# A convolution-attention block: the turns of its engines written out in another order

## The chip, the cores and the metric

One core of one Trainium2 chip runs the kernel. The engines are TensorE (PE in the profile; its weight loads are PEld), VectorE (DVE), ScalarE (ACT), GpSimd (POOL) and SyncE (SP, which here only issues transfers). The metric is the device time of one execution in microseconds, the median of the runs shown. A profile is one further execution, with its own time.

## The reference

Four images of 32 x 32 positions with 64 channels. Three parts follow one another, each with its residual:

```
x = x + conv_attention(group_norm(x))       # deformable, 4 groups, 9 taps per group
t = t + self_attention(layer_norm(t))       # 4 heads of 16, 1024 tokens per image
t = t + mixture(layer_norm(t))              # 8 experts, the best 2 of each token
```

In the first part qkv comes from a 1 x 1 product and a 3 x 3 depthwise convolution. From q another convolution gives offsets and a mask. For each position, group and tap the keys and values are read at a fractional place (four neighbours with bilinear weights), a softmax over the 9 taps is formed, and the values are summed by it:

```
out = gather(y0, x0) * (1 - wy) * (1 - wx) + gather(y0, x0 + 1) * (1 - wy) * wx \
    + gather(y0 + 1, x0) * wy * (1 - wx) + gather(y0 + 1, x0 + 1) * wy * wx
attn = softmax(einsum('bgnc,bgckn->bgnk', q, ks)); out = einsum('bgnk,bgckn->bgnc', attn, vs)
```

## The kernel before

The images go through three stages, and the stages of different images are put side by side by hand, in the order in which each engine's program is written. Engines meet only through semaphores.

**First stage** of image b (PE `first_stage`, DVE `statistics`, `split_queries`, `query_tokens`, `positions`; ACT `normalise`, `deviation`, `keep_images`, `mask_exp`, `table_half`). The image is normalised, qkv is built with 3 x 27 bf16 products for each of four banks (L633), the keys and values are transposed into a table of neighbourhoods in device memory (two transfers by SP), and the offsets give for each of 8 tiles of 128 positions the rows to fetch (`idx`), the weights `cw` and the mask.

**Sampling** of tile t (DVE `attend`; 32 tiles in all). POOL fetches neighbourhoods with one indirect transfer per tap and group (L338): 36 for a tile of image 0, 32 for the other images. There are two buffers of neighbourhoods, `nbr`, and two lists of rows, `slot`. `attend` ends with `fill(h, t + 2)` (L1072), which copies the rows of the tile after next into the list just used; only then may POOL start that tile. In the middle of `attend` ACT computes an exponential (`softmax_exp`, L467), and DVE waits for it.

**Hat products** (`whole_taps` on PE, `whole` on DVE and ACT). In images 1 to 3 the last tap of each group is not fetched but computed: piecewise linear hats of the places, times the keys and values of the whole image. Each image has four of these, numbered n = 4 (b - 1) + 0..3. They use the banks PA to PE and the buffers of the attention (`qs`, `probs`, `osum`).

**Attention and experts** of image c (`project`, `stacks`, `attention`, `mixture` on PE; `project`, `stacks`, `maxima`, `route`, `experts` on DVE; `project`, `stacks`, `later_stacks`, `head`, `finish` on ACT). For each of the 4 heads PE forms the scores once for the row maxima (`scores`, 16 products, read by `maxima`), puts the maxima back in as rows (`maxima_row`), and forms them again transposed in two units of 8 products, whose exponentials ACT takes (L524). The scores of head h + 1 lie between the 16 products of head h, by the list `SCORE_STEPS`. `keep_awake(n)` issues n products whose result nobody reads.

A function `turn(b, first, second, third)` on ACT and DVE writes one turn: the 8 samplings of image b, between them the first stages and hat products of images `first` and `second`, and the attention of image `third`. The calls are `turn(0, first=1, second=2)`, `turn(1, first=3, third=0)`, a loop over c = 1, 2 with `turn(c + 1, third=c)` (on ACT written out), and `turn(None, third=3)`. In turn 1 attention starts four tiles in, in turns 2 and 3 two tiles in. PE has no turns: its order is first stages 0 to 2 with the hat products of images 1 and 2, `project(0)`, `first_stage(3)`, `whole_taps(3)`, the attention of image 0, and a loop over images 1 to 3. On ACT the softmax of a tile comes after all the rest of its place in the turn: after the whole of `keep_images` at places 1 and 5, and after both units of a head.

At the start ACT, PE and DVE wait for the constants and for POOL's eleven fills (`zeroed`), and DVE alone builds the convolution weights: the taps product (L969), its three bf16 parts, and the bias rows (L977 to L985).

## Time and profile before

| | us |
|---|---|
| median of 3 runs (lowest, highest) | 1658.85 (1656.04, 1662.89) |
| the profiled execution's own time | 1661.34 |
| its span | 1659.5 |
| PE, DVE, POOL, ACT busy | 994.6, 1023.1, 1019.2, 433.2 |
| mean granted clock of TensorE (1 is 2.4 GHz) | 0.744 |

The span is the time between the first and the last record of the profiled execution; its own time is 1.84 us more. An engine's busy time is the sum of its instructions without waits. For POOL it is almost only the issue of gathers. A share of the span says little here, as the stretches have different limits: the start has no gathers, and the last 185 us have none either.

### The profile page before, as it was taken

Reading aid. Unit: us, or ns where it says so; the run is one execution under the profiler, and the core shown is the slowest. Engines: PE = TensorE matmul, PEld = TensorE weight load, DVE = VectorE, ACT = ScalarE, POOL = GpSimd, SP = SyncE. Lnnn points to the kernel's source line nnn. Section 1 sums busy time; section 2 is a strip of 40 time slices with the busy share of each in tenths; the row PEclk is TensorE's granted clock in tenths of the full one; section 3 lists DMA queues with packets and bytes.
Section 4 is the critical chain, followed back from the end, with each engine's and each line's share of the span. In section 5 each row is a group of like instructions: output and inputs, shape, how many; then the busy total and the mean of one; then the engine's idle time right before and its main releaser. Section 6 shows DMA issues by size and latency. Waiting matters only on the chain.

```text
span 1659.5 us, 14596 instructions
## 1 busy us (share of the span) xinstructions
PE 994.6 (60%) x4636; PEld 442.4 (27%) x4636; DVE 1023.1 (62%) x1349; ACT 433.2 (26%) x699; POOL 1019.2 (61%) x1071
## 2 busy tenths in 40 slices
PE   2866476758748687555766455750346448307877
PEld 1524242344324542211133211120122113103213
DVE  4335567356662865677577777576447774955637
ACT  2422221323113231323412233310113223004451
POOL 2067777777776577357777777777777777740000
PEclk9977687868679697767875767865556778558797
DMA  3123122132222222111212111222211221210000
GB/s 139 40 69 116 53 59 60 51 115 56 59 57 75 68 62 57 28 43 53 55 50 58 53 54 55 56 56 60 54 52 52 56 55 52 63 30 0 0 0 6
DMA packets 69879, 90.43 MB, mean 54 GB/s; under 512 B 46400, under 2 KB 47424, under 8 KB 69568
## 3 DMA queue, kind: packets, MB, share of 16 engines
q0 software_dynamic: 33792, 69.27, 15.1%
q1 hardware_dynamic: 10880, 17.31, 3.0%
q10 hardware_dynamic: 25152, 3.15, 1.2%
q8 instruction: 30, 0.49, 0.1%
q14 instruction: 25, 0.20, 0.0%
HBM read 76.56 MB, written 13.11 MB: 54 GB/s over the span
## 4 chain that ended last, share of the span: by engine, by line
PE 35%; DVE 30%; POOL 18%; issue 11%; ACT 5%; DMA 1%; DVEq 0%; POOLq 0%; ACTq 0%
POOL arena L338 18%; DVE arena L1115 5%; PE PA L811 4%; PE PA L720 4%; DVE arena L1092 3%; DVE arena L1095 3%; PE PB L832 3%; PE PC L861 3%; DVE arena L1113 3%; DVE arena L1066 3%; PE PA L633 2%; DVE pmax L1171 2%; PE PC L633 2%; PE PB L734 2%; PE PD L708 1%
## 5 line engine op out<-in xcount | busy, mean ns | idle before, releaser
L338 POOL DMA_INDIRECT arena<-neighbourhoods,arena x1056 | 1007.5, 954 | 454.7 <-issue 393.3
L811 PE MATMUL PA<-arena 96*128 96x512 bf16 x256 | 111.5, 456 | 190.6 <-DVE pmax L1171 163.4
L1171 DVE TENSOR_REDUCE pmax<-PA 128x1 f32<-128x512 f32 x256 | 167.4, 688 | 79.9 <-PE PA L811 79.2
L524 ACT ACTIVATE arena<-PC 128x512 f32<-128x512 f32 x256 | 146.6, 596 | 204.0 <-PE PC L861 202.5
L1092 DVE TENSOR_TENSOR arena<-arena,desk 128x2304 f32<-128x2304 f32 x32 | 81.7, 2554 | 101.8 <-DMA arena<-neighbourhoods,arena 84.2
L861 PE MATMUL PC<-arena 99*128 99x512 bf16 x256 | 111.8, 458 | 32.6 <-ACT arena L524 25.7
L1115 DVE TENSOR_REDUCE arena<-arena 128x64 f32<-128x2304 f32 x32 | 128.1, 4002 | 1.1
L595 PE MATMUL PA<-const,arena 128*64 128x128 f32 (+1 forms) x128 | 24.4, 355 | 163.8 <-DVEq L1272 129.1
L1066 DVE TENSOR_TENSOR arena<-PA,arena 128x1024 f32<-128x1024 f32 x48 | 58.8, 1224 | 84.7 <-PE PC L720 70.5
L811 PEld LDWEIGHTS PA<-arena 96*128 96x128 bf16 x256 | 24.9, 101 | 302.6 <-issue 298.7
L467 ACT ACTIVATE arena<-arena 128x36 f32<-128x36 f32 x32 | 7.4, 233 | 350.7 <-DVE arena L1102 350.7
L720 PE MATMUL PA<-arena 32*128 32x512 f32 x192 | 67.4, 784 | 32.0 <-DVE arena L1066 26.4
L832 PE MATMUL PB<-arena 128*32 128x512 f32 x512 | 81.2, 716 | 6.8 <-ACT ov L518 6.2
L607 PE MATMUL PE<-sel,ident 128*128 128x512 bf16 x308 | 83.0, 424 | 0.0
L1113 DVE TENSOR_TENSOR arena<-arena,desk 128x2304 f32<-128x2304 f32 x32 | 81.7, 2553 | 1.3
L1095 DVE TENSOR_REDUCE arena<-arena 128x144 f32<-128x2304 f32 x32 | 81.7, 2553 | 1.1
L633 PE MATMUL PC<-arena,wparts 128*128 128x512 bf16 x216 | 57.1, 427 | 34.0 <-DVE arena L952 22.6
L1191 DVE RECIPROCAL arena<-PA 128x512 f32<-128x512 f32 x8 | 26.8, 3354 | 67.2 <-PE PA L878 67.2
L720 PE MATMUL PC<-arena 32*128 32x512 f32 x192 | 67.4, 783 | 0.0
L708 PE MATMUL PD<-const,arena 128*128 128x128 f32 x192 | 38.7, 364 | 47.3 <-ACT arena L434 43.1
L595 PEld LDWEIGHTS PA<-const,arena 128*64 128x64 f32 (+1 forms) x128 | 17.8, 155 | 174.6 <-issue 173.3
L734 PE MATMUL PB<-arena 128*32 128x512 f32 x384 | 57.2, 671 | 9.3 <-DVE arena L1066 9.3
(239 smaller groups left out, 1585.0 us busy)
## 6 DMA issues: line engine op xcount, KB each, us to landing
arena<-neighbourhoods,arena POOLq DMA_INDIRECT x1056
neighbourhoods<-arena SPq DMA_DIRECT2D x8, 1280.0 KB, 5.6
arena<-taps_in SPq DMA_DIRECT2D x1, 2768.0 KB, 11.8
whole_entries<-arena ACTq DMA_DIRECT2D x12, 128.0 KB, 2.3
arena<-whole_entries ACTq DMA_DIRECT2D x24, 64.0 KB, 2.4
const<-consts_in SPq DMA_DIRECT2D x1, 1084.0 KB, 9.3
y_out<-arena SPq DMA_DIRECT2D x4, 256.0 KB, 2.6
arena<-select_in SPq DMA_DIRECT2D x1, 768.0 KB, 13.1
```

What stands on the lines that cost most here:

```text
L338: pool.indirect_dma_start(out=nbr[:, h, j, :], out_offset=None, in_=tables[b], in_offset=bass.IndirectOffsetOnAxis(ap=slot[:, h, j:j + 1], ...
L524: act.activation(PT[:, (u * T + m) % RING, :], t_bank[m % 2], ACT.Exp).then_inc(s["probs_ready"], 1)
L633: pe.matmul(bank, w[:, k, m0:m0 + P], xparts[i // 2][:, 16 * hf + ky:16 * hf + ky + 16, kx:kx + W], start=(k == 0 and i == 0), stop=False)
L720: last = pe.matmul(bank[:, 512 * (r % 2):512 * (r % 2) + 512], pick[rows, P * q:P * q + P], y_hat[n % 2][rows, 512 * hf:512 * hf + 512], s ...
L811: pe.matmul(s_bank[i % 2], qs[0:KS, q:q + P], ks[0:KS, k:k + 512], start=True, stop=True)\
L832: last = pe.matmul(pv_bank[q:q + 32, :], vslot[:, m, u // 2, :], PT[:, (u * T + m) % RING, :], start=(m < 4), stop=(m >= 4))
L861: pe.matmul(t_bank[m % 2], ks[0:KS + 3, k:k + P], qs[0:KS + 3, q:q + 512], start=True, stop=True)\
L1092: ch.link(V.tensor_tensor(prod.rearrange("p (g j c) -> p g j c", g=G, c=HC), keys, qdesk.unsqueeze(2).to_broadcast([P, G, 4 * K2, HC]), AL ...
L1095: ch.link(V.tensor_reduce(kd[:, :, :].rearrange("p j k -> p (j k)"), prod.rearrange("p (j c) -> p j c", c=HC), AX.X, ALU.add))
L1113: ch.link(V.tensor_tensor(pv, vals, wdesk.rearrange("p j k -> p (j k)").unsqueeze(2) .to_broadcast([P, 4 * GK, HC]), ALU.mult))
L1115: ch.link(V.tensor_reduce(otok[:, tile, :].rearrange("p (g c) -> p g c", g=G), prod.rearrange("p (g j c) -> p g c j", g=G, c=HC), AX.X, AL ...
L1171: V.tensor_reduce(pmax[:, i:i + 1], s_bank[i % 2], AX.X, ALU.max).then_inc(s["max_ready"], 1)
```

## The change

- ACT and DVE: `turn` is replaced by `turn0` to `turn3` and `tail`, each written out. All of image 1's first stage now comes ahead of the first sampling; the parts of images 2 and 3 stand between samplings, on ACT with `keep_images` split into `keep_queries` and `keep_values`. Image 3's hat products (`whole` 8 to 11) move from turn 1 to the end of turn 2, on PE behind `mixture(1)`.
- In turns 1 to 3 the scores of head h + 1 are formed in one go ahead of head h's two units (`apart=True`); DVE takes the maxima of head h + 1 before a sampling, and copies their row (`keep_row`) after it. ACT puts a tile's softmax between the two units of a head. In the tail the old interleaving stays (`apart=False`).
- `keep_awake` issues its products only for image 3.
- The turning of kv (64 products) and its copy move from the first stage into the hat products; `places` and `pick` get a buffer of their own, and `pick` is written for each image.
- Start: ACT normalises image 0 as soon as it has landed; PE no longer waits for the fills; POOL computes the taps product, the bias rows and `inside`. `positions` writes the rows to fetch ahead of the weights.
- The loops over turns and images on DVE and PE are written out.

```diff
+            pool.wait_ge(s["loaded_d"], 16)
+            by_tap = lambda a: a.rearrange("p (k m) -> p k m", m=M)
+            pool.tensor_tensor(by_tap(wt), by_tap(start_of("dw")), start_of("wqkv").unsqueeze(1).to_broadcast([P, K2, M]),
+                               ALU.mult).then_inc(s["taps_ready"], 1)
+            wb, left, b1, b2 = spare[0:96, 0:M], spare[0:96, M:2 * M], spare16[0:96, 0:M], spare16[0:96, M:2 * M]
+            chp = Chain(pool, s["steps0p"], 0)
+            chp.link(pool.tensor_tensor(wb, start_of("bias"), start_of("bias_dw"), ALU.mult))
...
+            pool.tensor_copy(wbias[0:32, :], wb[0:32]).then_inc(s["wbias_ready"], 1)
...
+            pool.tensor_copy(inside[:, :], start_of("inside")).then_inc(s["inside_ready"], 1)
...
         @block.scalar
         def _(act):
             act.wait_ge(s["loaded"], 16)
-            act.wait_ge(s["loaded_c"], 16)
-            act.wait_ge(s["zeroed"], 11)
...
             def whole(n):
 
                 if n % NW == 0:
+                    act.wait_ge(s["kv_turned"], n // NW + 1)
+                    act.activation(kv_tokens, PC[:, :].rearrange("p (i c) -> p i c", i=T), ACT.Copy)\
+                        .then_inc(s["kv_tokens_kept"], 1)
...
+            def unit(c, u):
+                for m in range(T):
+                    act.wait_ge(s["scoresT_ready"], c * (UNITS * T) + u * T + m + 1)
+                    act.activation(PT[:, (u * T + m) % RING, :], t_bank[m % 2], ACT.Exp).then_inc(s["probs_ready"], 1)
+                if u:
+                    keep_products(c, u - 1)
...
+            def heads(c, t):
+
+                later_stacks(c)
+                for h in range(NH):
+                    unit(c, 2 * h)
+                    sampling(t + h)
+                    unit(c, 2 * h + 1)
+
+            def turn0():
+                normalise(1)
+                deviation(1)
+                keep_queries(1)
+                keep_values(1)
+                mask_exp(1)
+                table_half(1, 1)
+                sampling(0)
+                for t in (1, 2):
+                    whole(2 * t - 2)
+                    whole(2 * t - 1)
+                    sampling(t)
+                normalise(2)
+                deviation(2)
+                sampling(3)
+                keep_queries(2)
+                keep_values(2)
+                table_half(2, 1)
+                sampling(4)
+                mask_exp(2)
+                for t in (5, 6):
+                    whole(NW + 2 * t - 10)
+                    whole(NW + 2 * t - 9)
+                    sampling(t)
+                sampling(7)
+
+            def turn1():
+                project(0)
+                normalise(3)
+                deviation(3)
+                sampling(8)
+                keep_queries(3)
+                keep_values(3)
+                table_half(3, 1)
+                sampling(9)
+                mask_exp(3)
+                hold(act, s["places_ready"], 3, s["act_mark"])
+                stacks(0)
+                heads(0, 10)
+                finish(0)
+                sampling(14)
+                sampling(15)
+
+            def turn2():
+                project(1)
+                stacks(1)
+                sampling(16)
+                heads(1, 17)
+                finish(1)
+                sampling(21)
+                for t in (22, 23):
+                    whole(2 * NW + 2 * t - 44)
+                    whole(2 * NW + 2 * t - 43)
+                    sampling(t)
+
+            def turn3():
+                project(2)
+                stacks(2)
+                sampling(24)
+                heads(2, 25)
+                finish(2)
+                for t in (29, 30, 31):
+                    sampling(t)
+
+            def tail():
+                project(3)
+                stacks(3)
+                later_stacks(3)
+                for u in range(UNITS):
+                    unit(3, u)
+                finish(3)
 
             act.sem_inc(s["probs_ready"], 2)
-            first_steps[0](0)
+            normalise(0)
+            act.wait_ge(s["loaded_c"], 16)
+            act.wait_ge(s["zeroed"], 11)
+            deviation(0)
 
             act.wait_ge(s["wfirst_ready"], 1)
             act.activation(wparts[2][64:], wparts[0][64:], ACT.Copy).then_inc(s["wfirst_kept"], 1)
...
-            def keep_awake(n):
-
-                for _ in range(n):
+            def keep_awake(c, n):
+
+                for _ in range(n if c == B - 1 else 0):
                     pe.matmul(PE[:, :], ident16[:, :], sel[:, 0:512], start=True, stop=True)
...
-                if b:
-                    for i in range(T):
-                        for y in range(4):
-                            last = pe.matmul(PC[32 * y:32 * y + 32, i * P:i * P + P], kvin[:, 4 * i + y, :], ident,
-                                             start=True, stop=True)
-                    last.then_inc(s["kv_turned"], 1)
...
             def whole_taps(b):
 
                 first = (b - 1) * NW
+                for i in range(T):
+                    for y in range(4):
+                        last = pe.matmul(PC[32 * y:32 * y + 32, i * P:i * P + P], kvin[:, 4 * i + y, :], ident,
+                                         start=True, stop=True)
+                last.then_inc(s["kv_turned"], 1)
                 pe.wait_ge(s["places_ready"], b)
-                pe.wait_ge(s["pick_ready"], 4)
+                pe.wait_ge(s["pick_ready"], 4 * b)
 
...
+                pe.wait_ge(s["kv_tokens_kept"], b)
...
+                        if apart and h < NH - 1:
+                            for i in range(2 * T):
+                                scores(c, h + 1, i)
                     for m in range(T):
-                        if h < NH - 1:
+                        if not apart and h < NH - 1:
                             for i in (SCORE_STEPS + [()] * 3)[hf * T + m]:
                                 scores(c, h + 1, i)
...
-                    if hf and h < NH - 1:
-                        maxima_row(c, h + 1)
+                        if h < NH - 1 and (hf, m) == ((0, 3) if apart else (1, T - 1)):
+                            maxima_row(c, h + 1)
...
-            whole_taps(3)
             for part in (stacks, attention, mixture):
                 part(0)
-            with pe.Fori(1, B) as c:
-                for part in (project, stacks, attention, mixture):
-                    part(c)
+            for part in (project, stacks, attention, mixture):
+                part(1)
+            whole_taps(3)
+            for part in (project, stacks, attention, mixture):
+                part(2)
+            project(3)
+            stacks(3)
+            attention(3, apart=False)
...
-                ch.link(V.tensor_tensor(by_tap(wt), by_tap(start_of("dw")), start_of("wqkv").unsqueeze(1).to_broadcast([P, K2, M]), ALU.mult))
+                dve.wait_ge(s["taps_ready"], 1)
...
-                V.tensor_tensor(flat[2][0:64], wleft[0:64], flat[1][0:64], ALU.subtract).then_inc(s["steps0"], 1)
...
-                V.tensor_copy(inside[:, :], start_of("inside"))
...
+                V.tensor_tensor(flat[2][0:64], wleft[0:64], flat[1][0:64], ALU.subtract).then_inc(s["wthird_ready"], 1)
...
+                ch.link(V.scalar_tensor_tensor(idx[:, bass.ds(b * T, T), :], flo[:, :, :, 0], float(TW * G), rowi[:],
+                                               ALU.mult, ALU.add))
+                if isinstance(b, int) and b == 0:
+                    for h in range(2):
+                        V.tensor_copy(slot[:, h, :], idx[:, h, :]).then_inc(s["slot_ready"], 1)
...
+                if b:
+                    V.tensor_copy(places, pos[:, :, K2 - 1::K2, :]).then_inc(s["places_ready"], 1)
+                    for r in range(4):
+                        rows = slice(32 * r, 32 * r + 32)
+                        V.tensor_copy(pick[rows, :].rearrange("p (y x) -> p y x", x=W),
+                                      cst("fold")[rows, 8 * r:8 * r + 8].unsqueeze(2).to_broadcast([32, 8, W]))\
+                            .then_inc(s["pick_ready"], 1)
...
+            def keep_row(c, h):
+
+                dve.wait_ge(s["rows_ready"], c * NH + h + 1)
                 V.tensor_scalar(qs[KS:KS + 3, h * N:h * N + N], PA[KS:KS + 3, :], 1.0, None, ALU.mult)\
                     .then_inc(s["row_kept"], 1)
...
+            def heads(c, b, t):
+
+                maxima(c, 0)
+                keep_row(c, 0)
+                for h in range(NH):
+                    if h < NH - 1:
+                        maxima(c, h + 1)
+                    attend(b, t + h)
+                    if h < NH - 1:
+                        keep_row(c, h + 1)
+
...
+            def turn0():
+                ch = Chain(dve, s["steps1"], S1)
+                statistics(1, ch)
+                split_queries(1, ch)
+                query_tokens(1, ch)
+                positions(1, ch)
+                attend(0, 0)
+                for t in (1, 2):
+                    whole(2 * t - 2)
+                    whole(2 * t - 1)
+                    attend(0, t)
+                ch = Chain(dve, s["steps1"], 2 * S1 + 1)
+                statistics(2, ch)
+                attend(0, 3)
+                split_queries(2, ch)
+                attend(0, 4)
+                query_tokens(2, ch)
+                positions(2, ch)
+                for t in (5, 6):
+                    whole(NW + 2 * t - 10)
+                    whole(NW + 2 * t - 9)
+                    attend(0, t)
+                attend(0, 7)
+                dve.sem_inc(s["stage2_done"], 1)
+
+            def turn1():
+                project(0)
+                ch = Chain(dve, s["steps1"], 3 * S1 + 2)
+                statistics(3, ch)
+                attend(1, 0)
+                split_queries(3, ch)
+                attend(1, 1)
+                query_tokens(3, ch)
+                positions(3, ch)
+                stacks(0)
+                heads(0, 1, 2)
+                routed = route(0)
+                attend(1, 6)
+                experts(0, *routed)
+                attend(1, 7)
+                dve.sem_inc(s["stage2_done"], 1)
+
+            def turn2():
+                project(1)
+                stacks(1)
+                attend(2, 0)
+                heads(1, 2, 1)
+                routed = route(1)
+                attend(2, 5)
+                experts(1, *routed)
+                for t in (6, 7):
+                    whole(2 * NW + 2 * t - 12)
+                    whole(2 * NW + 2 * t - 11)
+                    attend(2, t)
+                dve.sem_inc(s["stage2_done"], 1)
+
+            def turn3():
+                project(2)
+                stacks(2)
+                attend(3, 0)
+                heads(2, 3, 1)
+                routed = route(2)
+                attend(3, 5)
+                experts(2, *routed)
+                attend(3, 6)
+                attend(3, 7)
+                dve.sem_inc(s["stage2_done"], 1)
+
+            def tail():
+                project(3)
+                stacks(3)
+                for h in range(NH):
+                    maxima(3, h)
+                    keep_row(3, h)
+                routed = route(3)
+                experts(3, *routed)
 
             ch = Chain(dve, s["steps1"], 0)
             statistics(0, ch)
+            dve.wait_ge(s["zeroed"], 11)
             convolution_weights()
             filter_parts()
 
+            split_queries(0, ch)
```

## Rows read from the trace of the kernel before

**Rows 1.** List of groups by line: busy us, mean ns; idle before, releasers.
```profile
L338 POOL DMA_INDIRECT arena<-neighbourhoods,arena x1056 | 1007.5, 954 | 454.7 <-issue 393.3 <-DVE arena L1072 61.5
```

**Rows 2.** Timeline of POOL: start, duration, instruction, idle before it and its releaser.
```profile
87.35 1.09 POOL L338 DMA_INDIRECT arena<-neighbourhoods,arena  x1 [74.95 <-issue]
...
450.88 0.94 POOL L338 DMA_INDIRECT arena<-neighbourhoods,arena  x1 [0.30 <-issue]
...
553.55 0.95 POOL L338 DMA_INDIRECT arena<-neighbourhoods,arena  x1 [22.16 <-DVE arena L1072]
...
696.28 0.94 POOL L338 DMA_INDIRECT arena<-neighbourhoods,arena  x1 [22.21 <-DVE arena L1072]
...
746.69 0.94 POOL L338 DMA_INDIRECT arena<-neighbourhoods,arena  x1 [10.77 <-DVE arena L1072]
...
870.75 0.94 POOL L338 DMA_INDIRECT arena<-neighbourhoods,arena  x1 [3.40 <-DVE arena L1072]
...
1473.74 0.94 POOL L338 DMA_INDIRECT arena<-neighbourhoods,arena  x1 [0.30 <-issue]
```

**Rows 3.** Timeline of the start, of SP, POOL, ACT, DVE and PE.
```profile
1.69 4.03 SPq L290 DMA_DIRECT2D const<-consts_in  x1
5.76 0.43 SPq L291 DMA_DIRECT2D arena<-taps_in  x1
...
4.75 1.19 POOL L315 MEMSET arena<- 128x1320 f32 x1
...
12.58 1.28 ACT L352 ACT_TABLE_LOAD   x1 [12.58 <-POOL arena L326]
...
27.53 2.56 DVE L969 TENSOR_TENSOR arena<-arena 128x2304 f32<-128x2304 f32 x1
...
35.50 2.55 DVE L975 TENSOR_TENSOR wparts<-arena,wparts 64x2304 bf16<-64x2304 f32 x1
...
41.20 0.39 PE L637 MATMUL PC<-inside,wbias 96*128 96x512 bf16 x1 [0.73 <-DVE wbias L985]
```

**Rows 4.** DMA issues of the start: count, KB, us from issue to landing.
```profile
arena<-taps_in SPq DMA_DIRECT2D x1, 2768.0 KB, 11.8
...
const<-consts_in SPq DMA_DIRECT2D x1, 1084.0 KB, 9.3
```

**Rows 5.** Stretches (length; busy of PE, PEld, DVE, ACT, POOL; clock): projection 0, first stage 3.
```profile
478.20:501.32 23.12, 9.58 (x47) 6.43 (x48) 10.58 (x22) 7.44 (x10) 17.49 (x19) 0.65 0.18 51
501.32:544.42 43.10, 41.25 (x257) 21.55 (x258) 9.01 (x10) 13.61 (x21) 23.06 (x24) 0.96 0.24 71
552.66:562.20 9.54, 5.78 (x25) 5.14 (x26) 9.14 (x21) 3.06 (x7) 6.82 (x7) 0.50 0.38 127
```

**Rows 6.** Stretches: projection and stacks 3; stacks 3; stacks 2.
```profile
1491.48:1520.24 28.76, 21.08 (x90) 11.77 (x90) 10.11 (x13) 11.84 (x13) 0.00 (x0) 0.83 0.00 0
1504.20:1520.24 16.04, 12.00 (x45) 5.83 (x43) 6.12 (x5) 8.70 (x9) 0.00 (x0) 0.87 0.00 0
1201.50:1220.85 19.35, 16.95 (x42) 8.83 (x42) 13.86 (x13) 8.68 (x10) 15.01 (x15) 0.57 0.18 50
```

**Rows 7.** Stretches: maxima 0 with its row; five maxima of head 2.
```profile
695.41:712.00 16.59, 11.65 (x46) 5.52 (x46) 12.49 (x23) 6.47 (x12) 12.07 (x13) 0.81 0.17 48
...
755.28:758.47 3.19, 2.69 (x16) 0.73 (x14) 3.19 (x5) 2.64 (x5) 2.43 (x3) 1.00 0.20 53
```

**Rows 8.** Stretches of image 0: two units; last unit to routing's end; experts.
```profile
806.75:823.46 16.71, 13.93 (x42) 2.02 (x42) 8.03 (x8) 9.15 (x19) 12.75 (x14) 0.64 0.20 54
823.46:854.80 31.34, 26.80 (x122) 13.31 (x123) 16.26 (x31) 6.96 (x11) 24.03 (x25) 0.92 0.20 54
869.88:882.89 13.01, 4.28 (x7) 1.66 (x8) 12.85 (x12) 0.00 (x0) 9.39 (x10) 0.50 0.14 45
```

**Rows 9.** Stretches of image 1: first hats and pair of products; second pair.
```profile
186.73:229.93 43.20, 37.18 (x216) 21.56 (x216) 26.51 (x25) 16.19 (x23) 32.53 (x36) 0.83 0.21 56
244.90:275.27 30.37, 25.49 (x128) 7.41 (x128) 18.77 (x17) 2.17 (x4) 23.05 (x25) 0.77 0.23 58
```

205 lines of the change are left out of this document (64 added, 141 removed).

## The prediction

> **What bounds the kernel now.** I read the list of costliest groups first. The reader is to see that the busiest-looking engines (DVE, PE, POOL, 60 to 62% each) are not alike: POOL's 1056 gathers are one long stream. Of the 454.7 us that POOL idled before a gather, 61.5 waited for DVE's slot copy (L1072), and the rest is put down to issue [rows 1]. Of that rest 75.0 is the start, before the first gather [rows 2]; 318 remain, 0.30 for each gather. So a gather costs 0.954 + 0.301 = 1.255 us whatever the other engines do: 40.2 us for a tile of 32, about 45.4 for a tile of image 0 (eight from 87.35 to 450.88).
>
> The POOL timeline comes next. The span falls into three: 87.4 us until the first gather; 1387.3 us of gathers, until 1474.7; and 184.8 us after the last one, in which image 3 is attended to alone. The profiled execution took 1661.3 us, 1.8 more than its span and 2.5 more than the median 1658.85 of the runs; I sum against the span and correct at the end.
>
> In the middle part POOL stands still only where DVE has not released a slot in time. Four of these stalls are long: 22.16, 22.21, 10.77 and 3.40 us ahead of tiles 10, 13, 14 and 17, together 58.5 [rows 2]. All lie in or right after turn 1, which holds image 3's first stage and hat products and image 0's attention. The other 24 tiles of images 1 to 3 and all of image 0 run at POOL's pace, with slack. The rule of the ring is this: tile t+2 may be gathered when tile t is sampled. DVE then stays ahead as long as the sampling of tile t ends before the gathers of tile t+1 do. I call these moments E(t) and G(t).
>
> **Part 1, the start.** Before, ACT's first work waited for POOL's last fill until 12.58, though x was there, and DVE did the taps (2.56) and seven bias steps. The third weight part ended at 38.05 and the bias matmul ran at 41.20 [rows 3]. After, PE needs the constants, which land at 1.69 + 9.3 = 11.0 [rows 3, 4], and ACT's table load and two copies fit before that; so the whole normalising chain moves up by about 4.0, and DVE's weights would start at 23.5 instead of 27.53. POOL's taps product starts when the taps land, 5.76 + 11.8 = 17.6 [rows 3, 4]. Its length on POOL is not in the trace: not under DVE's 2.56, and three passes at the 1.19 us for 1320 elements of a POOL fill give 6.2. I take 5, nearer the POOL row: 22.6, just covered by the statistics; at 6.2 it adds 0.3. DVE then saves the 2.6 of the product, and the bias steps (about 3.1, from 38.05 to 41.15) run on POOL beside it. The first bank is then ended by the third weight part and not by the bias: 41.6 becomes 34.0, and everything behind it up to the first table is one unchanged chain. Gain 7.6; bounds 4 (only the wait for the fills is won) and 9. The first gather is then at 79.7.
>
> Of the product's length, the Trainium skill ("GPSIMD Engine Reference", 4.1 Engine selection) says elementwise work with two inputs belongs on VectorE, GPSIMD being about half as fast. An estimate from its 4497 ns for 2048 elements is 5.1 us here. By it the product would end at 22.7, still inside the statistics, so the rule's loss is paid beside other work; no run here shows it yet.
>
> **Part 2, turn 0.** The first stages are moved, not shortened. Each issue on PE, ACT and SP's two table transfers stays; only kv's 64 turning matmuls leave the first stage for the start of the hat products. The hat pair of a tile costs DVE 43.2 us with the first hats and 30.4 once they run [rows 9], the sampling itself 14.9, and a tile is allowed 45.4. Laid out from 78, where DVE ends image 0's positions: statistics about 10 (less than half of the 23.1 of [rows 5]), convolutions to offsets 43.1, positions and copies 11 make 142, so E(0) = 157; the hat pair, with 5 of its first hats beside this sampling, ends at 195, E(1) = 210 against G(2) = 79.7 + 3 x 45.4 = 215.9, and E(2) = 255 against G(3) = 261. Image 2's positions follow tile 4, whose sampling ends 16.8 (part 3) behind G(4) = 306.7: 323.5 + 11 + 43.2 + 2 + 14.9 gives E(5) = 395 against G(6) = 397.5, and E(6) = 440 against 443. I take no stall here; one of 1 to 4 us at tile 8 is possible. So G(7) = 450.9 - 0.3 - 7.6 = 443.0.
>
> **Part 3, turn 1.** From the last gather's end to PE's next projection, which needs that tile sampled, is 1491.48 - 1474.68 = 16.8 us [rows 2, 6]: a sampling costs at least this behind its gathers. E(7) = 459.8. Projection and statistics of image 3 take 23.1 until the convolutions, and 43.1 more until ACT gets to the softmax [rows 5]; the second table half, now ahead of it, is some 8 more (an estimate: five copies between transposes). So tile 9's softmax comes at 534 and E(9) = 542, near the 540 that its gathers allow. Then one long chunk stands before tile 10: positions 9.5 [rows 5], stacks 19.4 (the slower of two, as PE has been idle) [rows 6], maxima 0 with its row 16.6, and maxima 1 without products between: five took 3.19, so 16 take 10.2, with the small steps 12.3 [rows 7]. Sum 57.8; with the sampling E(10) = 614.7. G(11) would be 443.3 + 4 x 40.2 = 604.0: a stall of 10.8. The four long stalls, 58.5, go. After that a head costs DVE 1.2 + 12.3 + 14.9 = 28.4 under 40.2, and E(15) again follows its gathers.
>
> **Part 4, turns 2 and 3.** Image 3's hat products now stand in turn 2. Projection and stacks are 28.8, at PE's lower level 3.3 more [rows 6], and fit before tile 16. From G(20): softmax of tile 20 at 8.8; one unit left on ACT (half of 16.7), then 31.3 to the end of routing [rows 8]: 48.5. Sampling of tile 21: 63.4. Experts 13.0 [rows 8], the turned tokens 1, hats and first pair 43.2 [rows 9]: 120.6, and tile 22 is sampled at 135.5. G(23) is at 120.6: stall 14.9. The second pair and sampling end at 180.8 against G(24) = 175.7: stall 5.1. Projection, stacks and sampling (32.1 + 14.9) end at 227.8 against 221.0: stall 6.8. Two maxima, a row and sampling (28.9 + 14.9) end at 271.6 against 268.0: stall 3.6. Then heads cost 28.4 and POOL leads again. These four are new: 30.4.
>
> Leaving the warming matmuls out of turns 1 to 3 I cost at nothing: they fill PE's waits, and these stretches already count PE at its lower level. From below, 1 to 2 us per routing can be won, as 26 of them stand ahead of the products. Loops written out cost nothing that the trace shows. The part after the last gather keeps its order and its 184.8.
>
> **Sum.** -7.6 (start) - 58.5 (old stalls) + 10.8 + 30.4 (new ones) = -24.9: span 1634.6, profiled 1636.4, and against the median 1658.85 - 24.9 = 1634. With stalls between 20 and 55 this is 1614 to 1648.
>
> **Rivals.** A, the new stalls stay hidden: the gathers run through, and the time is 1634 - 41 = 1593. For it: each is small against the chunk that makes it. Against it: DVE's turn 2 holds some 330 us of work and waits in a budget of 322. Chance 0.12.
>
> B, the hat products are slower where they now stand. Their PE share was read at a clock of 0.77 to 0.83 [rows 9], and after routing PE is idle. At the lower level (1.2 of 2.4 GHz) PE's 25.5 busy us of 30.4 would be about 39, so 10 more for each pair: stalls 25 and 15 for 14.9 and 5.1, and the total 1634 + 20 = 1654, no change. It is also what the Trainium skill's rule says ("TensorE: Matmul & The Clock Gate", Part 1): an array that has been idle runs at half its clock, and the matmuls left out were what kept it busy. The trace agrees in part: 0.57 in the stacks of turn 3, but the warmers were there too [rows 6]. Chance 0.17.
>
> C, slower: the heads. ACT does a tile's softmax between two units, so a head is 13.5 + 0.5 + 2 units long where the second unit can't overlap sampling. At 8.4 us a unit [rows 8] that is 30.8, under POOL's 40.2. It decides from 13.1 us a unit: at 14.5, in eleven tiles, 31 us are added, 1665. For it: scores now have a time of their own instead of lying between products. Against it: 8.4 was read at a clock of 0.64, and at half the full clock it is 10.8. Chance 0.13.
>
> The forecast itself has 0.58. About 0.5% can be told from no change here, 8 us: faster is forecast and A, 0.70; same is B, 0.17; slower is C, 0.13. The range 1600 to 1662 takes in most of B and of A's side and leaves out C and A's end.
>
> **What would show it.** First gather near 79.7, and POOL's first elementwise product ending before DVE's first weight cast. Waits of L338 for L1072 of about 41 us, in tile 12 and tiles 24 to 27, none at tiles 10, 13, 14. Hat pairs of image 3 near 43 and 30; heads under 40; 185 from the last gather to the end. It is wrong if the gathers still stall early in turn 1, if a stall stands inside turn 0, or if tiles 13 to 22 don't follow at 40.2.

## The result and the profile after

Over 20 runs of each, the changed kernel takes 1652.57 us (1648.84 to 1656.79) and the kernel before 1660.75 us: a ratio of 0.9956, 95% interval 0.9943 to 0.9969. It is faster by about 8 us where 25 were forecast, and 1634 stands 18.6 below the time. The time lies in the range, and the sign is right; the size is not.

In the profiled execution the span goes from 1659.5 to 1650.5. The page's group of the gathers answers to [rows 1]:

```profile
span 1650.5 us, 13176 instructions
...
POOL 7077777777777766777777777765666777740000
PEclk9987887878659567765565766588565765557797
...
L358 POOL DMA_INDIRECT arena<-neighbourhoods,arena x1056 | 1008.4, 955 | 421.3 <-issue 367.3
```

The gathers still run from the third slice to the 36th, and PE's granted clock (tenths of full speed) is 5 or 6 in many of the slices in between. In the list of groups by line the rest of the idle time is named: 54.0 us before gathers ended with DVE's slot copy, against 61.5 before. So nearly as much waiting is left as there was. The timeline of POOL (start, duration, instruction, idle before and what ended it) tells where it now lies, and answers to [rows 2]:

```profile
85.22 1.15 POOL L358 DMA_INDIRECT arena<-neighbourhoods,arena  x1 [48.84 <-issue]
...
623.78 0.95 POOL L358 DMA_INDIRECT arena<-neighbourhoods,arena  x1 [13.30 <-DVE arena L1146]
...
1126.02 0.95 POOL L358 DMA_INDIRECT arena<-neighbourhoods,arena  x1 [19.65 <-DVE arena L1146]
...
1171.70 0.94 POOL L358 DMA_INDIRECT arena<-neighbourhoods,arena  x1 [6.04 <-DVE arena L1146]
...
1220.90 0.94 POOL L358 DMA_INDIRECT arena<-neighbourhoods,arena  x1 [7.66 <-DVE arena L1146]
...
1266.36 0.94 POOL L358 DMA_INDIRECT arena<-neighbourhoods,arena  x1 [5.83 <-DVE arena L1146]
...
1465.13 0.94 POOL L358 DMA_INDIRECT arena<-neighbourhoods,arena  x1 [0.30 <-issue]
```

The old stalls ahead of tiles 10, 13, 14 and 17 are gone. The new ones stand at exactly the five places forecast, tiles 12 and 24 to 27, but they add up to 52.5 us and not 41.2. The first gather has moved up by 2.1 us and not by 7.6. The last one ends at 1466.07 instead of 1474.68, and the part behind it is 184.4 for 184.8.

So two terms were mis-sized: the start by 5.5 us, the stalls by 11.3. Where each was lost shows in two more views. First, the start (timeline of DVE, ACT, POOL and PE, answering to [rows 3]):

```profile
16.81 1.28 ACT L375 ACT_TABLE_LOAD   x1 [5.81 <-DVE small L1017]
17.74 5.04 POOL L332 TENSOR_TENSOR arena<-arena 128x2304 f32<-128x2304 f32 x1 [5.34 <-DMA arena<-taps_in]
...
21.27 2.59 DVE L1029 SCALAR_TENSOR_TENSOR arena<-arena 64x1024 f32<-64x1024 f32 x1 [1.20 <-ACT arena L379]
...
24.51 0.39 POOL L337 CAST arena<-arena 96x256 bf16<-96x256 f32 x1
...
27.99 2.63 DVE L1050 SCALAR_TENSOR_TENSOR arena<-arena,wparts 128x2304 f32<-128x2304 f32 x1
...
28.27 2.61 POOL L340 CAST wbias<-arena 32x256 bf16<-32x256 f32 x1
...
32.12 2.62 DVE L1053 TENSOR_TENSOR wparts<-arena,wparts 64x2304 bf16<-64x2304 f32 x1
...
36.84 0.38 PE L712 MATMUL PC<-inside,wbias 96*128 96x512 bf16 x1
```

In the kernel before, ACT's table load for Sqrt (the first of these two lines) and DVE's difference of 64x1024 were:

```profile
15.04 1.28 ACT L357 ACT_TABLE_LOAD   x1
23.93 1.22 DVE L949 SCALAR_TENSOR_TENSOR arena<-arena 64x1024 f32<-64x1024 f32 x1 [1.20 <-ACT arena L361]
```

The difference took 1.22 and takes 2.59, while POOL multiplies beside it; the table is now loaded behind a wait; and the bias matmul, which ends the first bank, ends at 37.22, where 34.0 was forecast. Second, the stretches (length; busy us of PE, PEld, DVE, ACT and POOL; granted clock, DMA share, GB/s): the long chunk ahead of tile 10, the three routings, and projection with stacks ahead of tile 24.

```profile
546.10:607.90 61.80, 40.05 (x108) 16.57 (x109) 40.39 (x75) 16.70 (x26) 47.17 (x49) 0.58 0.19 52
...
719.80:755.00 35.20, 19.45 (x71) 11.32 (x72) 16.50 (x33) 7.41 (x12) 26.76 (x28) 0.69 0.22 55
1001.80:1038.70 36.90, 21.15 (x71) 11.58 (x72) 16.50 (x33) 7.42 (x12) 28.13 (x29) 0.64 0.21 53
1362.30:1399.70 37.40, 22.43 (x71) 12.47 (x72) 16.50 (x33) 7.49 (x12) 28.38 (x30) 0.59 0.21 55
...
1170.70:1205.00 34.30, 21.51 (x64) 13.63 (x64) 10.31 (x16) 13.12 (x14) 25.68 (x26) 0.51 0.19 49
```

DVE is busy for 16.5 of some 36 us in a routing: it waits for short matmuls, one step after another, and their clock is 0.59 to 0.69 where [rows 8] had 0.92.

### The profile page after: what moved, and what is told of

Read it like the earlier page. It is cut to its first block, busy times and chain, and to the rows that moved or that the text cites. A ratio compares the mean times of both kernels' runs of the same rounds, so it can differ in the third digit from the quotient of the medians.

```text
span 1650.5 us, 13176 instructions
## 1 busy us (share of the span) xinstructions
PE 1018.7 (62%) x4405; PEld 438.0 (27%) x4405; DVE 1023.8 (62%) x1348; ACT 430.0 (26%) x699; POOL 1038.2 (63%) x1080
## 3 DMA queue, kind: packets, MB, share of 16 engines
q0 software_dynamic: 33792, 69.27, 15.8%
## 4 chain that ended last, share of the span: by engine, by line
PE 26%; POOL 25%; DVE 25%; issue 17%; ACT 5%; DMA 1%; ACTq 0%; POOLq 0%; SPq 0%; DVEq 0%
POOL arena L358 25%; DVE arena L1189 4%; PE PA L884 3%; DVE pmax L1245 3%; DVE arena L1187 2%; DVE arena L1166 2%; DVE arena L1169 2%; PE PB L905 2%; DVE arena L1268 2%; PE PC L707 2%; PE PC L937 1%; PE PA L707 1%; PE PA L670 1%; PE PA L792 1%; DVE arena L1140 1%
## 5 line engine op out<-in xcount | busy, mean ns | idle before, releaser
L543 ACT ACTIVATE arena<-PC 128x512 f32<-128x512 f32 x256 | 142.7, 596 | 255.5 <-PE PC L937 254.1
L884 PE MATMUL PA<-arena 96*128 96x512 bf16 x256 | 129.7, 530 | 97.6 <-DVE pmax L1245 55.4
L670 PE MATMUL PA<-const,arena 128*64 128x128 f32 (+1 forms) x128 | 27.8, 392 | 196.3 <-DVEq L1393 63.2
L905 PE MATMUL PB<-arena 128*32 128x512 f32 x512 | 89.0, 782 | 6.7 <-ACT ov L538 5.5
L937 PEld LDWEIGHTS PC<-arena 99*128 99x128 bf16 x256 | 23.0, 103 | 212.4 <-issue 209.8
L707 PE MATMUL PC<-arena,wparts 128*128 128x512 bf16 x216 | 58.0, 432 | 34.6 <-DVE arena L1032 22.6
L806 PE MATMUL PB<-arena 128*32 128x512 f32 x384 | 57.2, 671 | 9.2 <-DVE arena L1140 9.2
L1140 DVE TENSOR_TENSOR arena<-PC,arena 128x1024 f32<-128x1024 f32 x48 | 58.3, 1214 | 0.1
```

The costliest lines, as they stand in the source:

```text
L543: act.activation(PT[:, (u * T + m) % RING, :], t_bank[m % 2], ACT.Exp).then_inc(s["probs_ready"], 1)
L884: pe.matmul(s_bank[i % 2], qs[0:KS, q:q + P], ks[0:KS, k:k + 512], start=True, stop=True)\
L905: last = pe.matmul(pv_bank[q:q + 32, :], vslot[:, m, u // 2, :], PT[:, (u * T + m) % RING, :], start=(m < 4), stop=(m >= 4))
L937: pe.matmul(t_bank[m % 2], ks[0:KS + 3, k:k + P], qs[0:KS + 3, q:q + 512], start=True, stop=True)\
L1140: V.tensor_tensor(weights[i % 2][:, 2 * pair:2 * pair + 2, :], bank[:, :].rearrange("p (c n) -> p c n", c=2), across, ALU.mult)\
```

## The experiments

The theories: (1) the warming matmuls (those of `keep_awake`) left out of images 0 to 2 were worth something, because the stretches between DVE's steps are now run at a lower clock; (2) POOL's elementwise work at the start stands in DVE's way; (3) the ring of two slots alone makes the stalls, so the same work in another order has none. Kernels timed together share their runs of the kernel before, and ratios are to that. e1 to e4 are one group, e5, e6, e7 and e9 the next, e10 and e11 a third. The kernel before took 1666.67, 1663.90 and 1663.68 us in them, against 1660.75 beside the changed kernel, which is in none of the three. So a kernel is best compared with another of its own group.

### e1_awake: warming matmuls for every image

```diff
-                for _ in range(n if c == B - 1 else 0):
+                for _ in range(n):
```

> The changed kernel with the warming matmuls given back to images 0 to 2. Theory 1 (leaving them out lets PE fall to its lower level, and that lengthened the stretches that make the stalls): the routing chunks before tiles 14, 21 and 29, which took 35.2, 36.9 and 37.4 us, go back to about 32 to 33; project and stacks before tiles 16 and 24 (34.4, 34.3) lose 2; POOL's waits for slots fall from 54 to about 43, and the time by 8 to 11 us, to a ratio of about 0.990 to the kernel before. Rival (the stretches are long for another reason, or the warmers stand in the way of the work behind them): chunks within 1 us of the changed kernel, time within 3 us of it, ratio about 0.995. If the warmers cost more than they give, routing is longer by 1 to 3 us each.

Measured: 1640.72 us, ratio 0.9843 (0.9811 to 0.9875). In the same group e3_table, which has the stalls of the changed kernel, took 1653.16: 12.4 us more. The stretches that answer to those above:

```profile
545.90:604.30 58.40, 40.93 (x121) 17.31 (x121) 40.54 (x74) 16.89 (x26) 44.68 (x46) 0.65 0.19 51
...
716.30:749.80 33.50, 28.48 (x122) 13.58 (x123) 16.46 (x33) 7.45 (x12) 25.66 (x26) 0.86 0.20 53
1000.00:1033.30 33.30, 28.27 (x122) 13.55 (x123) 16.46 (x33) 7.46 (x12) 25.49 (x26) 0.86 0.20 54
1353.70:1387.60 33.90, 28.88 (x123) 13.78 (x124) 16.50 (x33) 7.42 (x12) 25.72 (x27) 0.85 0.23 55
...
1165.70:1196.40 30.70, 24.16 (x90) 13.71 (x90) 10.34 (x15) 13.13 (x14) 22.78 (x23) 0.74 0.19 49
```

PE's clock in the routings is back at 0.86, and they take 33.5, 33.3 and 33.9 us; projection and stacks 30.7 for 34.3; the chunk ahead of tile 10 58.4 for 61.8. DVE and ACT are busy for the same time in each, so what was won is waiting for PE. The stalls are 11.3 ahead of tile 12 and 15.8, 6.1, 4.9 and 5.6 ahead of tiles 24 to 27: 43.7, which is within 2.5 of the forecast's 41.2. Theory 1 holds. In the four traces of the changed order without the warming matmuls (the changed kernel, e2, e3 and e5) the stalls sum to 50.2 to 53.2, in the two with them (e1 and e10) to 43.7 and 44.0: 6 to 9.5 us. Between the traces of e3_table and e1_awake lie 10.8 us: 9.5 of stalls, 1.6 at the first gather and 2.1 in the tail, less 2.4 by which the gathers between were longer. Neither the first gather nor the tail is touched by the warming matmuls of images 0 to 2.

### e11_route: warming matmuls of the routing alone

```diff
-            def keep_awake(c, n):
+            def keep_awake(c, n, always=False):
...
-                for _ in range(n if c == B - 1 else 0):
+                for _ in range(n if c == B - 1 or always else 0):
...
-                keep_awake(c, 26)
+                keep_awake(c, 26, True)
...
-                keep_awake(c, 22)
+                keep_awake(c, 22, True)
```

> The changed kernel with only the warming matmuls of the routing part (26 and 22) given back to images 0 to 2; projection, stacks and the transposes ahead of the router stay without. Theory 1 in its parts: the three routing chunks go from 35.2, 36.9 and 37.4 to about 33.5 each, projection and stacks ahead of tiles 16 and 24 stay at 34.4 and 34.3. Of the three only the routing of image 1, ahead of tile 21, has a stall behind it: the one at tile 24 falls from 19.7 to about 16, those at tiles 12, 25, 26 and 27 stay, the sum goes from 52.5 to about 49, and the time by 3 to 4 us. Rival (routing was the whole of e1_awake's gain): sum 44, time 9 us less than the changed kernel's.

Measured: 1649.24 us, ratio 0.9916 (0.9886 to 0.9946), 9 us more than e10_terms, which is of the same group, has all the warming matmuls, and has its first gather no earlier (83.22, here 83.12). The routings are 34.1, 33.1 and 32.2 us; projection and stacks stay at 34.4 and 34.3. The stalls at the five places are 12.6, 15.6, 8.4, 7.7 and 6.4, in all 50.6. A sixth, of 2.3, stands ahead of tile 8. The edit can't have made it, as it first acts behind that tile; the changed kernel had only 0.7 us to spare there. So the larger part of e1's gain came from projection and stacks, which have a stall behind them twice. Tile 26 shows it best: 7.6 to 7.7 in the five traces of this order without warming matmuls in that stretch, 4.8 and 4.9 in the two with them. At tile 12 it is 12.6 to 15.1 against 11.3. Routing's warming has one stall behind it (tile 24), and how much of that is routing is not shown: the chunk of hat products ahead of tile 22, which this edit doesn't touch, took 52.4 to 56.5 us in the traces of the changed order, and e2_bias, e3_table and e5_start, without warming matmuls, had stalls of 15.6, 16.8 and 15.4 there as well.

### e3_table: the table for Sqrt loaded early

```diff
             normalise(0)
+            act.activation(small[:, 120:121], xt[:, 0, 0:1], ACT.Sqrt, scale=0.0).then_inc(s["act_mark"], 1)
             act.wait_ge(s["loaded_c"], 16)
```

> The changed kernel with one small Sqrt on ACT (of a scratch column) ahead of its waits for the constants and fills, so that the table for Sqrt is loaded while ACT waits. Theory: the load of 1.28 us now stands behind the wait for DVE's variance (it began at 16.81), so DVE's reciprocal moves from 18.34 to about 16.9 and the normalised image with it, 1.4 us earlier. DVE's weights wait for POOL's product at 22.8 in any case, so of these 1.4 at most what stood between 22.8 and the first cast at 26.24 can be won: the cast at about 24.8, the first gather at about 83.8. Rival (POOL's bias steps, which end at 35.3 whatever ACT does, set the bias matmul): the bias matmul stays at 36.8 and the first gather within 0.5 of 85.22. Also a second look at the clock: if PE again falls to its lower level near 71 us, that is part of the new start and not chance.

Measured: 1653.16 us, ratio 0.9922 (0.9894 to 0.995); first gather 84.88. DVE's timeline:

```profile
16.91 0.16 DVE L1021 RECIPROCAL small<-small 128x1 f32<-128x1 f32 x1 [0.36 <-ACT small L375]
17.11 1.53 DVE L1023 TENSOR_SCALAR arena<-PA,small 128x512 f32<-128x512 f32 x2
19.84 3.88 DVE L1030 SCALAR_TENSOR_TENSOR arena<-arena 64x1024 f32<-64x1024 f32 x1 [1.20 <-ACT arena L379]
```

The reciprocal did come 1.4 us earlier, and nothing was won: the difference began at 19.84 and took 3.88. It ends at 23.72, against 21.27 + 2.59 = 23.86 in the changed kernel. POOL's product ended at 22.65 here, and 1.22 later is 23.87. It is as if the operation could begin only when POOL had finished. That is theory 2 in one line. The rival's numbers came out (bias matmul 36.67), but not for its reason.

### e2_bias: the bias steps on DVE

```diff
-            chp.link(pool.tensor_tensor(wb, start_of("bias"), start_of("bias_dw"), ALU.mult))
...
+                if b == 0:
+                    bias_rows(chp)
                 dve.wait_ge(s["xf_ready"], b + 1)
...
+                if b == 0:
+                    bias_parts(chp)
                 dve.wait_ge(s["x2_kept"], b + 1)
```

> The changed kernel, with the seven small bias steps taken from POOL and put on DVE into the two gaps where it waits for ACT (behind the normalising and behind the first difference); POOL keeps the taps product and the copy of inside. Theory 2 (POOL's small steps are long, 1.4 to 2.9 us each, and slow DVE beside them): the product's end stays near 22.8, the third weight part ends near 34.2 instead of 34.7, the bias matmul runs near 34.5 instead of 36.84, and the first gather moves up by about 2 us from 85.22. DVE's difference of 64x1024, 2.59 us against 1.22 before, stays long if POOL's product is what slows it, and returns to 1.22 if the small steps were. Rival (the weights end the chain anyway, or the lower PE clock at 71 us eats it): first gather within 0.7 us of 85.22. The total moves by what the first gather moves, too little for the ratio.

Measured: 1655.35 us, ratio 0.9929 (0.9902 to 0.9956). The bias matmul came at 38.39, later and not earlier, because the steps met POOL's product (17.77 to 22.81) too:

```profile
20.01 3.07 DVE L998 TENSOR_TENSOR arena<-arena 96x256 f32<-96x256 f32 x1
23.12 1.01 DVE L999 CAST arena<-arena 96x256 bf16<-96x256 f32 x1
24.16 1.22 DVE L1036 SCALAR_TENSOR_TENSOR arena<-arena 64x1024 f32<-64x1024 f32 x1
```

A step that took 0.41 in the kernel before lasts until 23.08, and the large difference behind it, clear of POOL's product, has its 1.22 again. So the product, not the small steps, held the difference up.

### e5_start: POOL left with one copy

The edit joins e3_table's early table with the product and all seven bias steps on DVE, four of them in the gap behind the first difference and three behind the third weight part:

```diff
-            pool.tensor_tensor(by_tap(wt), by_tap(start_of("dw")), start_of("wqkv").unsqueeze(1).to_broadcast([P, K2, M]),
-                               ALU.mult).then_inc(s["taps_ready"], 1)
...
+                if b == 0:
+                    taps_product()
                 dve.wait_ge(s["xf_ready"], b + 1)
```

> The changed kernel with the early table for Sqrt, and the taps product and the bias steps on DVE (the product behind the normalising, four bias steps into the gap behind the first difference, three behind the third weight part); POOL keeps only the copy of inside. Theory 2, as the last traces have it (a DVE operation with two inputs stands still until POOL's operation has ended: the first difference ended at 23.7 to 23.9 whether it began at 19.84 or at 21.27, and a bias step of 0.41 us took 3.07 beside POOL's product): with POOL empty the difference takes 1.22 us again and ends near 22.5, the first weight cast stands near 25.2 with 1.36, the third weight part ends near 33.1, the bias matmul runs near 34.2 instead of 36.84, and the first gather comes at about 82.5 where PE falls to its lower level by 73 us, 80.5 where it doesn't. Rival (moving the product to POOL did win its 2.6 us, and the start was slow for PE's clock alone): bias matmul at 36.5 or later, first gather at 84 to 86.

Measured: 1651.01 us, ratio 0.9935 (0.9905 to 0.9964); first gather 81.70, bias matmul 35.48.

```profile
18.84 2.55 DVE L997 TENSOR_TENSOR arena<-arena 128x2304 f32<-128x2304 f32 x1
21.42 1.22 DVE L1035 SCALAR_TENSOR_TENSOR arena<-arena 64x1024 f32<-64x1024 f32 x1
22.68 0.42 DVE L1003 TENSOR_TENSOR arena<-arena 96x256 f32<-96x256 f32 x1
```

DVE does the product itself and has the difference done at 22.64, 1.2 us before the kernel that gave the product away; then the weights run at their old durations. The bias matmul is 1.4 earlier than in the changed kernel, not 2.6: I had left out that nine matmuls, 2.0 us, follow the third weight part. Such a gain can be read in the trace and not in the time, whose interval overlaps that of e3_table.

### e4_order: the same pieces in another order

Image 3's statistics move ahead of tile 7, its positions with image 0's projection and stacks ahead of tile 9; image 3's four hat products are spread, one ahead of tile 15, one ahead of tile 16, two ahead of tile 17; image 1's projection and all behind it come later. A second buffer for sampled tokens (512 columns) lets a new image be sampled before the old one is projected. The first part of it on DVE:

```diff
+                ch = Chain(dve, s["steps1"], 3 * S1 + 2)
+                statistics(3, ch)
                 attend(0, 7)
...
-                project(0)
-                ch = Chain(dve, s["steps1"], 3 * S1 + 2)
-                statistics(3, ch)
+                split_queries(3, ch)
                 attend(1, 0)
-                split_queries(3, ch)
-                attend(1, 1)
                 query_tokens(3, ch)
                 positions(3, ch)
+                project(0)
                 stacks(0)
+                attend(1, 1)
                 heads(0, 1, 2)
...
                 experts(0, *routed)
+                whole(2 * NW)
                 attend(1, 7)
...
+                whole(2 * NW + 1)
+                attend(2, 0)
+                whole(2 * NW + 2)
+                whole(2 * NW + 3)
+                attend(2, 1)
                 project(1)
```

> The changed kernel's start and pieces in another order, with a second buffer for the sampled image (so that the next image's first tiles may be sampled before the projection). Image 3's statistics stand ahead of tile 7 instead of behind tile 7, its positions, image 0's projection and stacks together ahead of tile 9, so the two maxima stand alone ahead of tile 10; image 3's hat products come one window ahead of tile 15 (behind the experts), one ahead of tile 16 and two ahead of tile 17; image 1's projection and all behind it one or two tiles later. Theory 3 (the stalls come from where long chunks stand against a ring of two slots, and their lengths are those of the changed kernel's trace): the rule of the ring, run with those lengths, gives stalls of about 1, 2.5, 4 and 5 us ahead of tiles 12, 17, 20 and 21, 12 in all instead of 52.5; last gather near 1426, time near 1612, ratio about 0.971. Rival (DVE's total work is the limit, and a chunk taken away in one place comes back in another, or the first stage of image 3 doesn't run beside the sampling): stalls of 40 or more, ratio 0.99 or above.

Measured: 1603.55 us, ratio 0.9633 (0.96 to 0.9666). The group of the gathers in the list by line:

```profile
L358 POOL DMA_INDIRECT arena<-neighbourhoods,arena x1056 | 1010.6, 957 | 369.0 <-issue 366.5 <-DVE arena L1147 2.4
```

There is no stall left: 2.4 us in eight waits of 0.3 each. The last gather ends at 1415.95, some 50 us earlier. The rule of the ring had given 12. It was too pessimistic. One reason is in the trace: projection and stacks took 27.5 us in their new places and not 34.4. (That PE no longer has to wait there for a tile just sampled would explain it; no run tests that.) Theory 3 holds, and with it the reading that DVE's work fits beside the gathers. Only its clumps didn't.

### e6_hats: only the hat products moved

The order of e4_order from tile 15 on, second buffer included, with image 3's first stage and image 0's projection, stacks and heads where the changed kernel has them.

> The order of the last experiment in its later half only: image 3's first stage stays where the changed kernel has it, and so do image 0's projection, stacks and heads; the hat products come ahead of tiles 15, 16 and 17, window by window, and image 1's projection behind them. Theory 3 (the ring alone decides, each long chunk for itself): the stall of 13 us ahead of tile 12 stays, those at tiles 24 to 27 go, and 0 to 12 us come at tiles 17, 20 and 21 (the rule with the changed kernel's lengths gives 2.5, 4 and 5; with a projection and stacks of 27.5, as the last order had them, none). Sum 13 to 25, time 1615 to 1630, ratio 0.970 to 0.979. Rival (the gain of the last order came from image 3's first stage standing early): sum over 35, ratio over 0.985.

Measured: 1612.48 us, ratio 0.9695 (0.9662 to 0.9728).

```profile
L358 POOL DMA_INDIRECT arena<-neighbourhoods,arena x1056 | 1010.1, 957 | 380.6 <-issue 366.1 <-DVE arena L1148 14.5
```

One stall is left, 12.0 us ahead of tile 12, where the rule said 13; those at tiles 24 to 27 are gone and none has come at 17, 20 or 21. So of the 52.5 us the place of the hat products made 39, and the clump of image 3's first stage with image 0's projection and stacks 13: each clump pays for itself.

### e7_order_awake and e9_best

e7 is e4_order with e1's edit; e9 adds e5's start to it.

> The new order of e4_order with the warming matmuls given back to images 0 to 2. In the changed kernel they were worth 9 us of stalls (52.5 to 43.7). Theory 1 (they shorten routing and stacks, and that counts only where a stall follows): the routing chunks shrink from 35 to 37 us to about 33.5, but there is no stall left to take, so last gather and time stay within 3 us of e4_order, ratio 0.962 to 0.966. Rival (a PE kept awake helps the gathers or the part behind them as well): 5 us or more faster.

> The order of e4_order, the start of e5_start and the warming matmuls together. By the terms: no stalls, first gather at 80.5 to 82.5, 1332 us of gathers and 184.8 behind them: span 1598 to 1600, ratio 0.961 or a little under. By the rivals (start no better, warmers in the way): 1601 to 1606, ratio 0.963 to 0.966.

Measured: 1600.15 us, ratio 0.9614 (0.9581 to 0.9647), and 1600.54 us, ratio 0.9622 (0.9589 to 0.9655). The two can't be told apart from each other, nor from e4_order's ratio. In e7 the routing ahead of tile 23 is 33.2 us at a clock of 0.86, against e4_order's 35.2 at 0.69, and the waits are 3.9 us as against 2.4 (2.3 of the 3.9 stand ahead of tile 8, as in e11_route). The same 2 to 4 us for each stretch that were worth 8.8 in the changed order bring nothing that these times can tell once there is slack. These are the fastest versions, both faster than either kernel.

### e10_terms: both missed terms put back

e1's edit and e5's start in the changed kernel's order.

> The changed order with the warming matmuls for every image and with the start of e5_start: the two terms that the prediction had wrong, both put back. If they are the whole of what was missed, the stalls sum to about 44 (as in e1_awake: 11 at tile 12, 16, 6, 5 and 6 at tiles 24 to 27), the first gather comes at 81.7 to 83.3, and the time is about 1637 to 1640, near the forecast's 1634; ratio 0.981 to 0.985. Rival (something else was missed, and these two overlap): 1645 or more, ratio over 0.987.

Measured: 1640.19 us, ratio 0.9859 (0.983 to 0.9887). Stalls 11.3, 15.8, 6.1, 4.8 and 6.0, in all 44.0; first gather 83.22. The time is at the upper end of what was expected, and no better than e1's. What is left to 1634 is mostly the first gather, 3.5 us behind the forecast even with this start, and the 2.8 us of stalls.

## Why the prediction went wrong, step by step

**Right.** What bounds the kernel, and the rule of the ring: every old stall went, and each new one stands where the rule put it. Turn 0 has no stall, with 4.2 and 0.7 us to spare behind tiles 5 and 6 (forecast 2.5 and 3); that is little, as the stall of 2.3 at tile 8 in e7_order_awake and e11_route shows. Tiles 13 to 22 follow at POOL's pace, and the tail is unchanged. The experts with the first hats and the first pair took 56.5 for a forecast of 57.2, the second pair 30.3 for 30.4. Rival B, that they'd run slower there, fell: PE's clock is 0.78 and 0.83 in them, near the 0.83 and 0.77 of [rows 9].

```profile
1053.60:1110.10 56.50, 45.70 (x300) 27.05 (x300) 31.88 (x29) 17.12 (x23) 39.97 (x43) 0.78 0.24 58
1125.00:1155.30 30.30, 25.27 (x128) 7.20 (x128) 18.98 (x18) 2.17 (x4) 22.27 (x24) 0.83 0.23 53
```

That B's 1654 lies so near the measured 1652.57 is chance: none of its 20 us came in the hat products. Rival C fell as well: a head with its sampling takes 30.5 to 31 us, under 40.2. Rival A, hidden stalls, fell too. One slip changed nothing: of the 24 tiles of images 1 to 3, 20 ran without a long stall before, not 24.

**Wrong: the warming matmuls at nothing.** The sentence that costed them at nothing, and the bound beneath it (1 to 2 us per routing to be won), is the step that failed, by the larger amount. I took the durations of projection, stacks and routing from a kernel that ran them warmed ([rows 6, 8], clocks 0.57 to 0.92) and then removed what warmed it; that they "already count PE at its lower level" was not so for routing, read at 0.92. Three terms of the sum were too small by it. From the end of tile 20's gathers to the end of routing 48.5 were forecast and 53.2 measured (1038.7 - 985.5), and the stall at tile 24 was 19.65 for 14.9 (in the other traces without warming matmuls 15.4 to 16.8, so this term is the least sure). Projection and stacks were 34.3 for 32.1. The chunk ahead of tile 10 was 61.8 for 57.8, and tile 12's stall 13.3 for 10.8. e1_awake gives 8.8 of the 11.3 us back. The 2.5 that remain are spread over the five places (tile 27 alone has 2.0 too many, tile 26 then 1.9 too few), and no run takes them apart. I did quote the Trainium skill on this ("TensorE: Matmul & The Clock Gate", Part 1), and the trace agrees with its rule that an idle array falls to the lower level: with PE busy for 19 to 22 of 35 to 37 us in the routings, the mean clock is 0.59 to 0.69. But I applied it to the hat products, which are dense, and not to the stretches in which the warming matmuls stood.

**Wrong: the start, -7.6.** It became -2.1. Of the 5.5 us between, 2.7 were lost ahead of the first weight cast, which came at 26.24 and not at 23.5, in two parts. The table load: the prediction has one, and there are two. The one for the copies did come "before that", at 8.56, but the one for Sqrt stood behind the variance, 1.3 us. POOL's product: its length was right (5.04 for 5), and so was its end (22.78 for 22.6); its cost was not, as "covered by the statistics" left out that DVE has an operation with two inputs under it, which waits 1.4 us. e3_table shows that taking away the first part alone wins nothing: the second grows by as much. Another 0.6 went in the weights' four steps themselves, 8.5 us for 7.9, beside POOL's bias steps, which took 12.5 us for 3.1 and ended just ahead of the weights' matmuls. The last 2.2 us are PE's clock. It fell at 71 us in this execution, in the midst of dense matmuls, and from the bias matmul to the first gather it was 48.4 instead of 46.2 us. In e2_bias, e5_start and e11_route, where it doesn't fall, it is 46.2 again.

Adding up: -2.1 at the start, -58.5 + 52.5 at the stalls and -0.4 in the tail are -8.5 of the measured -9.0.

## What to carry to other kernels

Before a cheap-looking filler is costed at nothing, look for the rows whose durations were measured with it, and reprice those. Work moved to an idle engine is free only if that engine shares nothing with the one it relieves: lay the moved operation over the other's timeline, operation by operation. And where a ring of two slots couples two streams, don't add up the work of a turn but walk the ring tile by tile, since one clump longer than the slack stalls even where the totals fit; splitting one clump here took away 39 us of stalls and moving another 13, some six times what the change itself gained.

## What the runs showed of the hardware

**DVE and POOL exclude each other.** A DVE operation with two inputs in SBUF that began well inside an elementwise operation of POOL stood still until that had ended: it ended at 23.72, 23.86 and (the 96x256 step) 23.08, about its own duration behind the product's end, whether it began at 19.84, 21.27 or 20.01. Casts, with one input, waited too: e2_bias's cast at 23.12 took 1.01 us for 0.29, beside POOL's copy of `inside` (22.76 to 23.99). It goes the other way as well. POOL's cast of 96x256 took 0.39 us in a gap of DVE (24.51), and one of 32x256, a third of that, 2.61 beside DVE's 2.63 (28.27 to 30.88, against 27.99 to 30.62). The Trainium skill says this ("SBUF — State Buffer", Who interferes with whom): a VectorE instruction with two SBUF inputs contends with a GpSimd instruction that reads SBUF, and whichever comes second waits until the first is done. These traces agree with the 2.59 and 3.88 us of the difference above; by that rule it would have waited, where I had counted nothing. The Trainium skill's price rule ("GPSIMD Engine Reference", 4.1 Engine selection), that GPSIMD has about half VectorE's speed in work with two inputs, agreed as well: 5.04 us for 2.56.

**The clock can fall under dense work.** In the changed kernel PE's matmuls of 81 columns go from 0.39 us a pair to 0.63 at 71 us, and the granted clock from 1.00 to 0.50, though PE had been busy without a gap since 60. In e11_route, with the same start, they don't:

```profile
73.91 1.06 PE L720 MATMUL PE<-const,arena 128*128 128x128 f32 x4
```

is the table's first transposes behind them in the changed kernel, and

```profile
72.68 0.60 PE L720 MATMUL PE<-const,arena 128*128 128x128 f32 x4
```

the same in e11_route, whose first gather came at 83.12 and not 85.22. The fall is in eight of the twelve profiled executions, between 70 and 73 us. In six of them it lasts 3 to 7 us; in e9_best and e10_terms, where PE pauses soon after, the clock is still 0.50 at 90 us. From the bias matmul to the first gather the eight took 46.8 to 48.4 us, the other four 46.2. e5_start, e9_best and e10_terms have one start: the first shows no fall, the other two do. So it is not a matter of the start's order alone. What sets it stays open.
